# Two graph attention layers and the transitions around them: exponents of steps 11 to 13 ahead of a division, scores of layer 3 behind the products, fillers in layer 1

### What is the reference?

```python
h = relu(layernorm(x)); x = x + dot_product_attention(h)          # layer 0, one head
h = relu(layernorm(x)); x = x + multi_head_attention(h)           # layer 1, four heads of 32
h = relu(layernorm(x)); x = x + L2(h)                             # layer 2, GAT
h = relu(layernorm(x)); x = x + L3(h)                             # layer 3, GAT

def L3(h):                                    # L2 is the same but for its values, residual and ELU
    Wh = h @ W
    s1, s2 = Wh @ a[:128], Wh @ a[128:]
    e = leaky_relu(s1[:, :, None] + s2[:, None, :], 0.2)
    e = where(adj > 0, e, NEG_BIG)
    return softmax(e, axis=2) @ Wh

def L2(h):                                    # gated values, layernorm over them, then
    h_prime = attention @ values + values     # attention as above
    return elu(h_prime)
```

### What was edited?

Steps 8 and 9 of both GAT layers are no longer fused, and the mask of step 15 goes from VectorE to GpSimd, so that GpSimd masks all of steps 2 to 15. The exponents of steps 11, 12 and 13 stand ahead of the last products and the division of the first half. Layer 2's `ELU` and the `LN` behind it stand three steps later, and layer 3's first `T`, `SC`, `SV`, `SB` and `G` behind all products and the second division of layer 2. In layer 1, 4 products stand ahead of and 11 behind the row of maxima of unit 1; the last but one head's sums are divided later, layer 2's `SV` stands behind the loop, and two of its `G` ahead of the second `LN`.

```diff
@@ -58,8 +58,9 @@
 DVE_LOW1 = (21, 22, 24, 25, 26, 28, 29, 30, 31)
 AW = 2 * (DH + 1)
 ACT_ROWS = ((2, 0),)
-DVE_MASK = ((2, 15), (3, 15))
-FUSED = (0, 1, 8, 9)
+DVE_MASK = ()
+Z_AHEAD = (11, 12, 13)
+FUSED = (0, 1)
 Z_PLACES, P_PLACES = 12, 8
 S1_ROW0, S1_ROW1 = DK, 3 * DH
 
@@ -69,7 +70,7 @@
 
 L2_BEFORE = ((4, ("OT", 0)), (5, ("WO", 0)), (6, ("LN", 2, 0)), (8, ("ROOT", 2, 0), ("NR", 2, 0)),
              (9, ("T", 2, 0)), (10, ("V", 2, 0), ("SC", 2, 0)), (11, ("LN2", 0)), (12, ("ROOT2", 0)),
-             (16, ("SV", 2, 0)))
+             )
 
 
 def make_schedule():
@@ -150,7 +151,7 @@
         while waiting and (owed >= 1 or waiting[0][0] == "M"):
             item = waiting.pop(0)
             if item[0] == "M":
-                rows.append(item)
+                rows += [("FILL", 1, 4), item, ("FILL", 1, 11)] if item == ("M", 1, 1) else [item]
             else:
                 put(item)
             owed -= 1 if item[0] == "S1" else 0
@@ -159,20 +160,24 @@
         if s >= LAG and not opens:
             put(("AV", 1, s - LAG))
         put(*rows)
-        if s >= LAG and (s - LAG) % HT == HT - 1:
+        if s >= LAG and (s - LAG) % HT == HT - 1 and s - LAG != steps - HT - 1:
             put(("OUT", 1, (s - LAG) // HT))
+        if s == steps:
+            put(("OUT", 1, 2 * HEADS - 2))
         put(*beside[s])
-    put(("SB", 2, 0), ("WARM", 3), ("OT", 1), ("WARM", 3), *[("G", 2, 0, t, 0) for t in range(HT)], ("WO", 1), ("N2", 0))
+    put(("SV", 2, 0), ("WARM", 4), ("OT", 1), ("SB", 2, 0), ("WARM", 1), *[("G", 2, 0, t, 0) for t in range(HT)], ("WO", 1),
+        ("N2", 0), *[("G", 2, 1, t, 0) for t in range(2)])
 
 
     for layer in (2, 3):
         g = [[[("G", layer, hf, t, kh) for t in range(HT)] for kh in range(2)] for hf in range(2)]
         if layer == 2:
-            put(("LN", 2, 1), ("WARM", 12), ("NR", 2, 1), ("T", 2, 1), ("WARM", 3), *g[1][0][0:2], ("V", 2, 1))
-            put(("SC", 2, 1), ("SA", 2, 0), ("V2", 0), ("LN2", 1), *g[1][0][2:], ("WARM", 12), ("SV", 2, 1), ("SB", 2, 1))
+            put(("LN", 2, 1), ("WARM", 12), ("NR", 2, 1), ("T", 2, 1), ("WARM", 3), ("V", 2, 1), g[1][0][2])
+            put(("SC", 2, 1), ("SA", 2, 0), ("V2", 0), ("LN2", 1), g[1][0][3], ("WARM", 12), ("SV", 2, 1), ("SB", 2, 1))
             put(("WARM", 13), ("N2", 1), *g[0][1], ("V2", 1), ("C", 2, 0), ("CM", 2, 0), ("CB", 2, 0))
         else:
-            put(("ELU", 1), ("LN", 3, 1), ("V", 3, 0), ("WARM", 6), ("NR", 3, 1), ("T", 3, 1), ("WARM", 2), *g[0][0][2:])
+            put(("T", 3, 0), ("WARM", 2), ("SC", 3, 0), ("SV", 3, 0), ("SB", 3, 0), ("ELU", 1), ("LN", 3, 1), ("V", 3, 0),
+                ("WARM", 7), ("NR", 3, 1), ("T", 3, 1), ("WARM", 3), *g[0][0])
             put(*g[1][0][0:2], ("SC", 3, 1), ("SV", 3, 1), ("SB", 3, 1), g[1][0][2], *g[0][1], ("V", 3, 1), ("SA", 3, 0))
             put(("WARM", 1), ("C", 3, 0), ("CM", 3, 0), ("CB", 3, 0), g[1][0][3])
         steps = 2 * T
@@ -181,18 +186,18 @@
         for t in range(HT):
             beside[1 + t] += [("G", layer, 1, t, 1)]
         beside[HT + 1] += [("C", layer, 1)]
-        beside[HT + 2] += [("CM", layer, 8), ("CB", layer, 1)]
-        beside[HT + 3] += [("CM", layer, 9)]
+        beside[HT + 2] += [("CM", layer, T)] * (T in FUSED) + [("CB", layer, 1)]
+        beside[HT + 3] += [("CM", layer, T + 1)] * (T + 1 in FUSED)
         if layer == 2:
-            beside[T + 4] += [("ELU", 0)]
-            beside[T + 5] += [("LN", 3, 0), ("NR", 3, 0)]
-            beside[T + 6] += [("T", 3, 0)]
-            beside[T + 7] += [("SC", 3, 0)]
-            beside[T + 8] += [("SV", 3, 0)]
-            beside[T + 9] += [("SB", 3, 0), ("G", 3, 0, 0, 0), ("G", 3, 0, 1, 0)]
+            beside[T + 7] += [("ELU", 0)]
+            beside[T + 8] += [("LN", 3, 0), ("NR", 3, 0)]
         for s in range(steps + LAG):
             if s < steps:
-                put(*([("ZF", layer, s)] if s in FUSED else [("Z", layer, s), ("ZM", layer, s)]), ("EXP", layer, s))
+                if s not in Z_AHEAD:
+                    put(*([("ZF", layer, s)] if s in FUSED else [("Z", layer, s), ("ZM", layer, s)]))
+                put(("EXP", layer, s))
+            if s == T + LAG - 1:
+                put(*[item for ahead in Z_AHEAD for item in (("Z", layer, ahead), ("ZM", layer, ahead))])
             if s >= LAG:
                 put(("AV", layer, s - LAG))
             if s - LAG in (T - 1, 2 * T - 1):
@@ -807,9 +812,17 @@
                 for _ in range(products):
                     pe.matmul(bank[:, at], ident_b[:], mask_a[:, 0, 0:HALF], start=True, stop=True)
 
+            def keep_busy(unit, products):
+
+                for _ in range(products):
+                    pe.matmul(bank[:, acc1_bank(unit - 1), HALF - P:], ident_b[:], mask_a[:, 0, 0:P], start=False, stop=False,
+                              skip_group_check=True)
+
             for kind, *at in SCHEDULE:
                 if kind == "T":
                     transpose_rows(*at)
+                elif kind == "FILL":
+                    keep_busy(*at)
                 elif kind == "QK":
                     project_qk(*at)
                 elif kind == "V":
@@ -1193,6 +1206,8 @@
                 inverse = bank[:, acc1_bank(u), HT * AW:HT * AW + HT].unsqueeze(2)
                 dve.wait_ge(av_done, nth("AV", 1, u * HT + HT - 1))
                 dve.reciprocal(inverse, sums[:, :, 0, DH:DH + 1]).then_inc(rec1_s, 1)
+                if u == 2 * HEADS - 1:
+                    dve.wait_ge(o_ready, u)
                 dve.tensor_copy(o_sum[:], sums[:, :, 1, 0:DH]).then_inc(rec1_s, 1)
                 dve.wait_ge(rec1_s, 3 * u + 2)
                 dve.tensor_tensor(o_sum[:], sums[:, :, 0, 0:DH], o_sum[:], ALU.add).then_inc(rec1_s, 1)
```

### Where does the old version spend its time?

How to read it: one execution, slowest core, us unless ns; L and a number is a source line. 1 busy time by engine, 2 the same in 40 slices (tenths; PEclk the granted TensorE clock), 3 DMA queues, 4 the chain that set the end, 5 groups by cost and what they waited for, 6 DMA issues and landing times. The chain is left out here.

```text
span 233.7 us, 4985 instructions; the slowest of 8 cores (226.6 to 233.7 us)
## 1 busy us (share of the span) xinstructions
PE 201.1 (86%) x1735; PEld 135.5 (58%) x1735; DVE 177.7 (76%) x521; ACT 104.4 (45%) x157; POOL 113.7 (49%) x109
## 2 busy tenths in 40 slices
PE   6878899989997999988899796998897497797893
PEld 6644577675332435454465665574686395686883
DVE  2789972868796549778879999777979808979772
ACT  2274565333344335554556562322565414145741
POOL 4310564242719547868852665076484600207680
PEclk9999999999999569999999997999999758769998
DMA  5998000000212101000000000000000000000011
GB/s 123 265 334 242 9 3 0 3 3 11 53 34 55 51 22 49 6 3 0 4 3 0 0 3 3 0 3 1 0 0 3 0 0 3 3 0 0 1 46 45
DMA packets 8632, 8.08 MB, mean 35 GB/s; under 512 B 2208, under 2 KB 7584, under 8 KB 8608
## 3 DMA queue, kind: packets, MB, share of 16 engines
q1 hardware_dynamic: 8608, 7.76, 11.8%
HBM read 5.65 MB, written 0.52 MB: 26 GB/s over the span
## 5 line engine op out<-in xcount | busy, mean ns | idle before, releaser
L1392 POOL TENSOR_TENSOR p_lo<-p 128x1024 f16<-128x1024 f32 (+1 forms) x34 | 55.0, 1624 | 42.4 <-ACT p L906 42.2
L906 ACT ACTIVATE p<-bank 128x1024 f32<-128x1024 f32 (+1 forms) x48 | 42.2, 882 | 39.6 <-PE bank L639 25.6
L795 PE MATMUL bank<-v,adj_sb 128*128 128x129 f32 x256 | 37.1, 298 | 5.8 <-ACT adj_sb L926 4.8
L795 PEld LDWEIGHTS bank<-v,adj_sb 128*128 128x128 f32 x256 | 33.3, 206 | 8.2 <-issue 4.0
L1428 POOL TENSOR_TENSOR p<-p,mask_t 128x512 f32<-128x512 f32 x22 | 25.8, 1187 | 21.7 <-DVE p L1269 21.7
L1156 DVE CUSTOM_DVE_ANT_0 junk<-bank,mask_a 128x512 bf16<-128x512 f32 x40 | 26.3, 687 | 10.5 <-PE bank L597 8.8
L1156 DVE CUSTOM_DVE_ANT_0 junk<-bank,mask_a,mx_half 128x512 bf16<-128x512 f32 x40 | 28.5, 748 | 6.3 <-PE bank L597 4.9
L926 ACT ACTIVATE adj_sb<-p,s_col 128x512 f32<-128x512 f32 x32 | 22.5, 719 | 22.4 <-POOL p L1428 17.5
L638 PE MATMUL bank<-mask_t,ident_b 128*128 128x512 bf16 x64 | 25.3, 395 | 0.8 <-issue 0.8
L639 PE MATMUL bank<-st_q,st_k 97*128 97x512 f16 x64 | 25.6, 399 | 0.0
L684 PEld LDWEIGHTS bank<-v,p 128*128 128x128 bf16 x256 | 17.0, 100 | 10.3 <-issue 7.9
(11 more groups left out here) (154 smaller groups left out, 383.9 us busy)
## 6 DMA issues: line engine op xcount, KB each, us to landing
adj_sb<-in_adj SPq DMA_DIRECT2D x8, 512.0 KB, 10.5
x_sb<-in_x SPq DMA_DIRECT2D x2, 256.0 KB, 3.9
st_k<-high SPq DMA_DIRECT2D x16, 32.0 KB, 1.9
st_q<-high SPq DMA_DIRECT2D x16, 32.0 KB, 1.9
out<-x_sb SPq DMA_DIRECT2D x4, 128.0 KB, 1.8
w_v<-in_v SPq DMA_DIRECT2D x4, 64.0 KB, 6.5
st_k<-low SPq DMA_DIRECT2D x8, 32.0 KB, 1.9
st_q<-low SPq DMA_DIRECT2D x8, 32.0 KB, 1.9
```

The costliest lines, as they stand in the source:

```text
L795: last = pe.matmul(bank[:, bk, col:col + VW], p_gat[:, gat_step(layer, s) % P_PLACES, tile_cols(n)], values[:, kt], start=first, stop=(kt ...
L906: act.activation(p32[:, at, 0:width], flat, ACT.Exp, scale=scale).then_inc(exp_done, 1)
L1392: pool.tensor_tensor(p_lo[:, at, cols], p32[:, at, cols], p_hi[:, at, cols], ALU.subtract)\
```

### How long did it take before?

| | us |
|---|---|
| median of 3 runs (lowest to highest) | 235.72 (235.35 to 236.51) |
| profiled execution, its own time | 235.51 |
| its slowest core (5), span | 233.7 |
| spans of the 8 cores | 226.6 to 233.7 |
| busy on core 5: TensorE | 201.1 (86%) |
| VectorE | 177.7 (76%) |
| GpSimd | 113.7 (49%) |
| ScalarE | 104.4 (45%) |

### What did the forecast say?

The prediction took the order in VectorE's queue to bound layer 2's second half. 9.6 us won, less 3.0 and 1.2 given back, is net 5.4; fillers 1.3: 235.7 - 5.4 - 1.3 = 229.0 us, range 225.0 to 233.0.

### Did it help?

Faster: a run takes 3.6% less time than it did.

| | before | after |
|---|---|---|
| median of 4 runs each, us (lowest to highest) | 235.76 (235.35 to 236.51) | 227.25 (226.08 to 228.81) |
| profiled execution, its own time, us | 235.51 | 226.08 |
| span of its slowest core, us | 233.7 (core 5) | 224.3 (core 6) |
| spans of the 8 cores, us | 226.6 to 233.7 | 222.5 to 224.3 |

The changed kernel takes 0.964 of the time before, 95% interval 0.956 to 0.972. The forecast was 229.0 us in a range of 225.0 to 233.0.

The account below looks back on a forecast made before the run.

Parts of the forecast that it names:

- The second division moves 9.6 us: Layer 2's second half: with GpSimd masking without a gap, the second division moves from 194.3 to about 184.7 us.
- The half is bound by the order in VectorE's queue, exponents behind the division: Layer 2's second half: exponents behind the first half's division keep GpSimd waiting 2.66 us, and TensorE runs dry.
- The lower clock: Layer 2's second half: TensorE runs dry, and its last 16 products then take 3.79 us at the lower clock.
- The first division 0.8 us later: Layer 2: the division of the first half starts about 0.8 us later, off the chain that paces the half.
- 4.2 us given back behind the second division: Way into layer 3: 3.0 us for VectorE's wait on the scores and 1.2 us for two more maxima.
- Layer 3's end within half a us: Layer 3's second half: only GpSimd's eight masks pace it, and the end stays within half a us.
- Late sums and early maxima cancel: Between layers 1 and 2: about 1 us from late sums is offset by two maxima ahead of the layer norm.
- The fillers in layer 1: Layer 1, core 5 at half clock: fillers holding the clock win most of 5.9 us; counted as 1.3 us.
- The strongest way to the other side: Both layers: GpSimd needs 1.6 us a mask, TensorE enters layer 3 at half clock; about 237.5 us; slower 0.06.

### Why was the prediction right or wrong?

The main cause of the gain: in the kernel before, layer 3's first transposition and its score columns stood among layer 2's last products in TensorE's queue, and layer 2's ELU and layer norm ahead of the last exponents in VectorE's. TensorE's two items waited for VectorE and ScalarE, and the products behind them, whose inputs were ready, waited with them, up to 5.1 us, and then ran at 1.2 GHz. With TensorE's items alone moved behind the products, the time between layer 2's two divisions (the stretch) fell from 18.5 to 18.95 us to 12.8 us on six of eight cores; with the ELU and the layer norm of the first half moved too, to 10.7 us and the kernel from 234.8 to 229.3 us; all parts together gave 9.3 us. The way from layer 2's second transposed rows to layer 3's last division, which holds what is given back behind the stretch, became 5.6 us shorter with both moved, and 6.1 us with all parts. The second cause is the fillers in layer 1, which alone took 3.0 to 3.5 us off the kernel. The Trainium skill, "PSUM — Partial Sum Buffer", section "Engine vs sequencer instructions", says that matmuls start and complete in program order. The trace agrees: step 13's products started 5.1 us after their input was there, behind the score columns.

- "The second division moves 9.6 us": the stretch shrank by 9.66 us from slowest core to slowest core, but its start, the first division, came 1.0 us later, so that the second division moved 8.6 us. The sum went by what paces the changed kernel, GpSimd's masks and the last exponential and products, and that was right: from the mask of step 7 to the second division it took 11.3 us, where the forecast had 10.9.
- "The half is bound by the order in VectorE's queue, exponents behind the division": this is the step that failed. With the exponents moved ahead and all masks on GpSimd, and nothing else changed, the stretch was still 15.5 to 18.3 us, 16.5 to 17.0 on six of eight cores. The kernel's median was 1.9 us lower, and the way to layer 3's last division 2.5 us shorter, 0.8 of it in layer 3. On top of the other part the exponents are worth 1.4 us of the stretch (10.7 to 9.3). VectorE's order had one more share, but by other items than the division: the ELU and layer norm ahead of the last exponents, 2.1 us (12.8 to 10.7). The prediction had seen the score products between the last ones, but took them for a symptom.
- The lower clock: 2.3 to 2.8 us of the stretch. Holding it with fillers, the order left as it was, gave 16.2 us. The Trainium skill, "TensorE: Matmul & The Clock Gate", section "What's actually happening", has two levels, 1.2 GHz idle and 2.4 GHz busy. The trace agrees: the same 8 score products took 1.83 us at a granted clock of 0.50 and 1.02 us at 1.00.
- "The first division 0.8 us later": 0.4 us from the exponents (22.77 to 23.17 us behind layer 2's second transposed rows with that part alone). The other 0.6 us in the changed kernel come from the new way between layers 1 and 2.
- "4.2 us given back behind the second division" (3.0 for VectorE's wait on the scores, 1.2 for two maxima): 4.0 us between the slowest cores, from the second division to layer 3's first (25.90 to 29.92 us). That it met the forecast is luck. The 4.0 us hold 0.5 us by which layer 3's first division stands later behind the exponents, and 1.7 us of a clock that fell. On the slowest core the clock had fallen to 0.50: of the 11.07 us to layer 3's second transposed rows, 2.97 us are seven fillers at that clock. On three cores that kept the clock the same fillers took 1.67 us and this way 8.1 us, and up to layer 3's first mask they gave back 1.8 us and not 3.6.
- "Layer 3's end within half a us": it missed by size. First to last division took 8.4 us instead of 9.68. With step 15 masked by GpSimd, ScalarE has one exponential left behind GpSimd's last mask and not two, and the last division comes 1.56 us behind that mask and not 2.45; the exponents and masks alone already gave 8.4. The later first division takes 0.5 us of it back, which leaves 0.8 us (18.69 to 17.88 us from layer 3's first mask to its last division).
- "Late sums and early maxima cancel": wrong. On cores with full clock this part cost 1.5 us up to layer 2's second transposed rows and 0.6 us behind it; with the old way put back both were gone. On core 4 the last head's division came 0.8 us earlier behind layer 2's first transposed rows (12.36 us instead of 13.17), but the score values behind it took 1.0 us and VectorE waited 0.6 us for their spreading, and the two maxima, 1.22 us long, then stood ahead of the layer norm's statistics.
- The fillers in layer 1, counted as 1.3 us: mis-sized. Alone they made the kernel 1.5% faster (1.1 to 1.8%), about 3.5 us: without them some core of every profile lost 4 to 5 us there, and the slowest core is what is timed.
- "The strongest way to the other side", GpSimd at 1.6 us a mask and 237.5 us: it did not come. In the changed kernel one mask of layer 2 took 1.61 us, while VectorE ran a sum and two rows of exponents, but the median was 1.16 us. Of the 8.5 us between 229.0 and 237.5, 14 masks at 0.44 us more are 6.2; for the other 2.3 us the prediction gave no working.

That the sum, 229.0 us, came so near the measured 227.25 us is in part luck, as it holds one wrong cause and its missed terms go both ways: 2.2 us more from the fillers and an end 0.8 us better stand against 2.1 us lost between layers 1 and 2.

### What carries over to other kernels?

In an engine's queue look for the item with the longest wait, and ask what behind it was ready already: here an early start of the next layer cost more than it saved, because its input came from engines still busy with this one. Measure the whole way too: TensorE's items alone took 6 us off the stretch, but 2.2 us off the way to the end of layer 3. Running one part alone tells which of two reorderings is worth something; here it was not the exponents (2.5 us of the way alone) but the moved items (5.6 us). On several cores, a clock that falls on one of eight is paid in full.

### What did the runs show of the hardware that was not expected?

- The granted clock fell in layer 1 on 1 to 3 of 8 cores running the same program, at the same place (74 to 86 us), and 15 products of 128 columns around one wait kept it up on all 24 cores of three profiles.
- Fillers meant to keep the clock cost more once it has fallen: behind layer 2's second division seven of 512 columns took 2.97 us instead of 1.67, and the transposition behind them started 3.12 us after its rows began to be made instead of 0.79 us.
- GpSimd masked 11 tiles of 128x512 in a row at about 1.20 us each in layer 2 (13.15 us), and in layer 3 in 12.33 us, where no ELU and no layer norm ran on VectorE beside it. In layer 2 the three masks that ran beside these took 1.61, 1.33 and 1.34 us.
